# Second part of a convolution and spectral-filter kernel: filter parts as rows of the array, 64x64 quarters, and another order of half-steps

### What is the reference?

```python
# x: (32, 56, 56, 64). A sign-binarised 3x3 convolution, block-sparse attention values and a
# residual give tokens; a mixture of four spectral units then works along 3136 tokens:
def _stu_conv(phi, u, n):                       # phi: (L, 16) filters, u: (b, sl, 64)
    Vf = jnp.fft.rfft(phi, n=n, axis=0)         # n = 4096
    Uf_p = jnp.fft.rfft(u, n=n, axis=1)
    Uf_m = jnp.fft.rfft(u * sgn3, n=n, axis=1)
    U_plus = jnp.fft.irfft(Vf[None, :, :, None] * Uf_p[:, :, None, :], n=n, axis=1)[:, :sl]
    U_minus = jnp.fft.irfft(Vf[None, :, :, None] * Uf_m[:, :, None, :], n=n, axis=1)[:, :sl]
    return (U_plus, U_minus * sgn[None, :, None, None])
def _compute_spectral(u, sigma, phi, Mpp, Mpm):
    U_plus, U_minus = _stu_conv(phi, u, PADDED_SL)
    s = sigma ** SIGMA_POW
    out = jnp.einsum('btkd,k,kde->bte', U_plus, s, Mpp)
    return out + jnp.einsum('btkd,k,kde->bte', U_minus, s, Mpm)
# and three taps: out = out + einsum('btd,de->bte', u shifted by i, M_u[i])
```

### What does the change do?

The real and imaginary part of a frequency's spectrum become the 128 rows of the operand (64 channels each), so that the complex sum is formed inside one product: `products` does 64 products of 128 rows, 64 output rows and 64 columns a step, block s of frequencies on column half s of the array. `xd` has no zeros any more, and `pr` and `prt` are half as large. `transform_r` becomes 128 products of 64x64x64 a step on the four quarters of the array. `kernel_unit` makes 32 products of 64 output rows and 128 columns on two column halves instead of 8 of 128 and 256. `inverse_f2` keeps 8 products of 512 columns, with 64 rows each instead of 128. VectorE does 2 transposes of 128x1024 a step instead of 8 of 64x1024; the copies of transform and filters take 128 partitions. A half-step is now: transform of the next step, inverse, half of the products, two filter units; the PSUM banks are shared out anew (transform 0 to 3, filters and inverse 4 to 7, products 6 and 7). Both engines copy one bank of each filter unit. `idft` has 4 slots and `zr` 2. The instruction `pe.sem_inc(gate, 1)` is new; nothing waits for that semaphore.

```diff
-            gk_odd = p2("gk_odd", [P, 2 * F2, 2, C])
+            gk_odd = p2("gk_odd", [P, 2, 2 * F2, C])
-            xd = p2("xd", [P, F2, 2, 2, B])
-            pr = p2("pr", [P, 2, 2 * C, F2])
-            prt = p2("prt", [P, 2, C * B])
-            idft = p2("idft", [P, 2, 2, 2 * R])
+            xd = p2("xd", [P, 2, 2, F2, 2 * B])
+            pr = p2("pr", [P, 2, C, F2])
+            zr = p2("zr", [P, 2, B, C])
+            prt = p2("prt", [P, C * B])
+            idft = p2("idft", [P, 4, 2 * R])
-            zr = p2("zr", [P, B, C])
-        gk = (shared[:, :, :].rearrange("p k n -> p (k n)").rearrange("p (n g e) -> p n g e", g=2, e=C), gk_odd[:, :, :, :])
+        gk = (shared[:, :, :].rearrange("p k n -> p (k n)").rearrange("p (s n e) -> p s n e", s=2, e=C), gk_odd[:, :, :, :])
...
             def kernel_unit(half, u, bank):
-                for q in range(4):
-                    e = 8 * u + 2 * q
+                for q in range(8):
                     for n in range(2):
-                        last = nc.tensor.matmul(psum[:, bank + q // 2, (q % 2) * 4 * C:(q % 2 + 1) * 4 * C].rearrange("p (s g n) -> p s g n", s=2, g=2),
-                                                x_parts[:, n, e:e + 2, :].rearrange("p e d -> p (e d)"),
-                                                y_parts[:, half, n, :, :, :], start=n == 0, stop=n == 1)
+                        for g in range(2):
+                            last = nc.tensor.matmul(psum[g * C:(g + 1) * C, bank + q // 4, (q % 4) * P:(q % 4 + 1) * P].rearrange("p (s n) -> p s n", s=2),
+                                                    x_parts[:, n, 8 * u + q, :], y_parts[:, half, n, :, g, :], start=n == 0, stop=n == 1)
                 last.then_inc(kern_done, 1)
...
-                for n in range(8):
-                    pair = 8 * h + n
-                    last = nc.tensor.matmul(psum[:, n // 4, (n % 4) * P:(n % 4 + 1) * P], sa[:, k % 2, pair * P:(pair + 1) * P],
-                                            dft_rv[:, k % 2, :], start=True, stop=True)
-                last.then_inc(r_done, 1)
-            def products(j, k, banks):
+                pe.sem_inc(gate, 1)
+                for m in range(16):
+                    b = 16 * h + m
+                    for s in range(2):
+                        for g in range(2):
+                            last = nc.tensor.matmul(psum[g * C:(g + 1) * C, 2 * (m // 8) + s, (m % 8) * C:(m % 8 + 1) * C],
+                                                    sa[s * C:(s + 1) * C, k % 2, b * C:(b + 1) * C],
+                                                    dft_rv[s * C:(s + 1) * C, k % 2, g * C:(g + 1) * C], start=True, stop=True)
+                        if m % 8 == 7:
+                            last.then_inc(r_done, 1)
+            def units_copied(count):
+                pe.wait_ge(kern_ready, ACT_EARLY + count)
+                pe.wait_ge(kern_ready_dve, DVE_EARLY + count)
+            def has_units(j, k):
+                return not isinstance(j, int) or 4 * j + k < VLO - 2
+            def products(j, k, h):
                 v = 4 * j + k
-                if banks.start == 0:
+                if h == 0:
                     pe.wait_ge(xd_ready, 8 * v + 8)
-                    pe.wait_ge(kern_ready, 4 * len(early_act) + 24 * (2 * j + k // 2))
-                    pe.wait_ge(kern_ready_dve, 4 * len(early_dve) + 8 * (2 * j + k // 2))
-                for n in banks:
-                    due(pe, pr_ready, 8 * v + n - 3)
-                    for m in range(4):
-                        f2 = 4 * n + m
-                        last = nc.tensor.matmul(psum[:, n % 4, m * P:(m + 1) * P], xd_cols[:, f2, :],
-                                                gk_cols[k // 2][:, (k % 2) * F2 + f2, :], start=True, stop=True)
+                if has_units(j, k) or 4 * j + k == VLO - 2 and h == 0:
+                    units_copied(4 * v + 2 * h)
...
+                for n in range(2 * h, 2 * h + 2):
+                    for m in range(8):
+                        f2 = 8 * n + m
+                        for s in range(2):
+                            last = nc.tensor.matmul(psum[s * C:(s + 1) * C, 6 + n % 2, m * C:(m + 1) * C], xd[:, k % 2, s, f2, :],
+                                                    gk[k // 2][:, s, (k % 2) * F2 + f2, :], start=True, stop=True)
                     last.then_inc(prod_done, 1)
             def inverse_f2(j, k, h):
-                v = 4 * j + k - 2
-                if h == 0:
-                    pe.wait_ge(idft_loaded[k % 2], 32 * j + 16 * (k // 2))
-                pe.wait_ge(turned, 8 * v + 4 + 4 * h)
-                for n in range(2 * h, 2 * h + 2):
-                    due(pe, zr_ready, 4 * v + n - 1)
+                step_v, v, e = 4 * j + k, 4 * j + k - 2 + h, 1 - h
+                slot = (k - 2 + h) % 4
+                if e == 0:
+                    pe.wait_ge(idft_loaded[slot], 16 * j + (16 if k - 2 + h >= 0 else 0))
+                pe.wait_ge(turned, 2 * v + e + 1)
+                if has_units(j, k) or 4 * j + k == VLO - 2 and h == 0:
+                    units_copied(4 * step_v + 2 * h - 1)
+                else:
+                    pe.wait_ge(zr_ready, 4 * v + 2 * e)
+                pe.sem_inc(gate, 1)
+                for n in range(2 * e, 2 * e + 2):
                     for s in range(2):
-                        last = nc.tensor.matmul(psum[s * C:(s + 1) * C, 4 + n % 2, :], idft[:, k % 2, s, :], prt[:, s, n * BANKF:(n + 1) * BANKF],
-                                                start=True, stop=True)
+                        last = nc.tensor.matmul(psum[s * C:(s + 1) * C, 4 + n % 2, :], idft[s * C:(s + 1) * C, slot, :],
+                                                prt[s * C:(s + 1) * C, n * BANKF:(n + 1) * BANKF], start=True, stop=True)
                     last.then_inc(f2_done, 1)
-            def next_kernel(j, k, n):
-                if not isinstance(j, int) or 4 * j + k < VLO - 2:
+            def next_kernel(j, k, h, n):
+                if has_units(j, k):
+                    v = 4 * j + k
                     half = (k // 2 + 1) % 2
-                    if k % 2 == 0 and n == 0:
+                    if k % 2 == 0 and h == 0 and n == 0:
                         pe.wait_ge(y_loaded[half], 16 * (j + 1 + k // 2))
-                    if n == DVE_UNIT + 1:
-                        pe.wait_ge(kern_ready_dve, 4 * (len(early_dve) + 4 * j + k + 1))
+                    if n == 0:
+                        if isinstance(j, int) and v < 2 and 2 * v + h < 3:
+                            units_copied(max(2 * (2 * v + h) - 1, 0))
+                        else:
+                            pe.wait_ge(zr_ready, 4 * v + 2 * h - 4)
                     else:
-                        pe.wait_ge(kern_ready, 4 * (len(early_act) + 12 * j + 3 * k + n))
-                    kernel_unit(half, 4 * (k % 2) + n, 6)
+                        pe.wait_ge(pr_ready, 4 * v + 2 * h + 2)
+                    kernel_unit(half, 4 * (k % 2) + 2 * h + n, 4 + 2 * n)
...
             def step(j, k):
                 for h in range(2):
+                    if live(j, k, -1):
+                        transform_r(*((j, k + 1) if k < 3 else (j + 1, 0)), h)
+                    if live(j, k, 2 - h):
+                        inverse_f2(j, k, h)
                     if live(j, k, 0):
-                        transform_r(j, k, h)
-                        next_kernel(j, k, h)
-                    if live(j, k, 2):
-                        inverse_f2(j, k, h)
-                if live(j, k, 0):
-                    products(j, k, range(0, 2))
-                    next_kernel(j, k, 2)
-                    products(j, k, range(2, 6))
-                    next_kernel(j, k, 3)
-                    products(j, k, range(6, 8))
+                        products(j, k, h)
+                        next_kernel(j, k, h, 0)
+                        next_kernel(j, k, h, 1)
...
-            def copy_unit(half, u, count, bank):
+            def copy_unit(half, u, count, bank, banks):
                 dve.wait_ge(kern_done, count + 1)
-                for odd in range(2):
-                    unit = psum[odd * C:(odd + 1) * C, bank:bank + 2, :].rearrange("p t (m s g n) -> p s n g (t m)", m=2, s=2, g=2)
-                    for s in range(2):
-                        nc.vector.tensor_copy(gk[half][s * C:(s + 1) * C, :, :, C // 2 * odd + 4 * u:C // 2 * odd + 4 * u + 4],
-                                              unit[:, s, :, :, :]).then_inc(kern_ready_dve, 1)
-            for n in early_dve:
-                copy_unit(0, n, n, early_bank(n))
-            dve.wait_ge(xd_zeroed, 2)
+                for t in banks:
+                    nc.vector.tensor_copy(gk[half][:, :, :, 8 * u + 4 * t:8 * u + 4 * t + 4].rearrange("p s n e -> p (s n) e"),
+                                          psum[:, bank + t, :].rearrange("p (m n) -> p n m", m=4)).then_inc(kern_ready_dve, 1)
             def copy_x(j, k, h):
                 v = 4 * j + k
```

(143 more changed lines are left out.)

96 lines of the change are left out of this document (40 added, 56 removed).

### What does the profiler show before the change?

The page is one execution under the profiler, slowest core; times in us unless marked ns, Lnnn a source line. Parts: engine busy times, 40 slices in busy tenths (PEclk is TensorE's granted clock), DMA queues, the critical chain, the costliest instruction groups (busy, mean ns, idle before and its releaser), DMA issues.

```text
span 1544.5 us, 23666 instructions
## 1 busy us (share of the span) xinstructions
PE 1198.1 (78%) x8274; PEld 890.1 (58%) x8274; DVE 1037.6 (67%) x1359; ACT 843.2 (55%) x1335; POOL 297.9 (19%) x81
## 2 busy tenths in 40 slices
PE   2257467999999987699999999999999982865444
PEld 2256456777777764577777777777777750321111
DVE  5246856888988886377777777777777772733222
ACT  0025346777777774677777877777777750000000
POOL 1009405565656666000000000000000000000000
PEclk9997678999999998899999999999999995987677
DMA  9977244888898887554444444444444478999996
GB/s 209 149 190 205 84 93 155 210 208 228 220 233 222 217 211 178 121 174 119 117 102 108 111 109 111 113 117 118 118 118 119 116 196 184 377 326 321 313 299 215
DMA packets 191891, 275.41 MB, mean 178 GB/s; under 512 B 28097, under 2 KB 169681, under 8 KB 170129
## 3 DMA queue, kind: packets, MB, share of 16 engines
q1 hardware_dynamic: 186491, 271.89, 65.9%
q10 hardware_dynamic: 5356, 2.94, 0.9%
HBM read 153.17 MB, written 120.47 MB: 177 GB/s over the span
## 4 chain that ended last, share of the span: by engine, by line
PE 39%; DMA 24%; DVE 15%; issue 7%; ACT 6%; another core or an unknown queue 5%; SPq 4%; ACTq 0%; DVEq 0%
DVE prt L1100 8%; PE psum L781 8%; PE psum L811 7%; DMA zv<-inv_r_store 7%; DMA t_store<-x 7%; PE psum L672 5%; PE psum L731 5%; PE psum L797 3%; PE psum L854 3%; PE psum L702 3%; DVE gk_odd L1073 3%; DVE shared L1073 3%; DMA out_dram<-res_odd 2%; DMA out_dram<-res_ahead 2%
## 5 line engine op out<-in xcount | busy, mean ns | idle before, releaser
L1100 DVE STREAM_TRANSPOSE prt<-pr 64x1024 f32<-64x1024 f32 x256 | 317.4, 1240 | 49.9 <-PE psum L811 42.9
L854 PE MATMUL psum<-zv,idft_v_crop 128*98 128x512 f32 x256 | 136.0, 694 | 113.7 <-DMA zv<-inv_r_store 113.7
L1310 ACT COPY pr<-psum 128x512 f32<-128x512 f32 x256 | 144.6, 592 | 58.1 <-PE psum L797 57.3
L672 PE MATMUL psum<-y_parts,x_parts 105*128 105x256 bf16 x1024 | 134.6, 275 | 51.5 <-DVE gk_odd L1073 23.4
L854 PEld LDWEIGHTS psum<-zv,idft_v_crop 128*98 128x98 f32 x256 | 48.7, 196 | 201.5 <-issue 172.0
L731 PE MATMUL psum<-bits,conv_same 128*128 128x196 bf16 x768 | 143.0, 253 | 26.4 <-ACT convc L1264 23.1
L1087 DVE COPY xd<-psum 64x512 f32<-64x512 f32 x128 | 87.5, 684 | 110.3 <-PE psum L781 107.4
L731 PE MATMUL psum<-near,conv_next 128*128 128x196 bf16 x768 | 142.6, 253 | 0.0
L702 PE MATMUL psum<-u,dft_a_crop 98*128 98x512 f32 x256 | 127.4, 624 | 19.1 <-ACT spec_a L1255 19.1
L781 PEld LDWEIGHTS psum<-dft_rv,sa 128*128 128x128 f32 x1024 | 120.9, 194 | 33.4 <-DVE xd L1087 25.6
L672 PEld LDWEIGHTS psum<-y_parts,x_parts 105*128 105x128 bf16 x1024 | 97.9, 99 | 71.9 <-DVE shared L1073 26.6
(11 more groups left out here) (132 smaller groups left out, 1770.6 us busy)
## 6 DMA issues: line engine op xcount, KB each, us to landing
shared<-in_x SPq DMA_DIRECT2D x60, 784.0 KB
inv_r_store<-zr SPq DMA_DIRECT2D x128, 256.0 KB, 4.8
sa<-spec_a_store SPq DMA_DIRECT2D x31, 1024.0 KB, 6.3
spec_a_store<-spec_a SPq DMA_DIRECT2D x60, 512.0 KB, 9.3
zv<-inv_r_store SPq DMA_DIRECT2D x15, 2048.0 KB, 35.7
t_store<-x SPq DMA_DIRECT2D x32, 784.0 KB
res_odd<-t_store SPq DMA_DIRECT2D x16, 784.0 KB
out_dram<-res_odd SPq DMA_DIRECT2D x16, 784.0 KB
```

The source lines that it names most:

```text
L672: last = nc.tensor.matmul(psum[:, bank + q // 2, (q % 2) * 4 * C:(q % 2 + 1) * 4 * C].rearrange("p (s g n) -> p s g n", s=2, g=2), x_parts ...
L854: nc.tensor.matmul(psum[0:A, m % 8, :], idft_v_crop[:, n, :], zv[:, g, 8 * n:8 * n + 8, h, :], start=True, stop=True).then_inc(v_inverse, 1)
L1100: nc.vector.transpose(prt[g * C:(g + 1) * C, h, e * B:(e + C // 2) * B].rearrange("p (e b) -> p e b", b=B), pr[h * C:(h + 1) * C, (k - 1) ...
L1310: nc.scalar.copy(pr[:, k % 2, :, 4 * n:4 * n + 4], psum[:, n % 4, :].rearrange("p (m c) -> p c m", m=4)).then_inc(pr_ready, 1)
```

### What were the times without the change?

| | before |
|---|---|
| time, median of 3 runs | 1555.87 us |
| profiled execution, its own time | 1546.26 us |
| its span in the profile | 1544.5 us |
| TensorE matmuls busy | 1198.1 us (78%), 8274 records |
| TensorE weight loads busy | 890.1 us (58%), 8274 records |
| VectorE busy | 1037.6 us (67%) |
| ScalarE busy | 843.2 us (55%) |
| window 700 to 1000 us: TensorE / VectorE / ScalarE busy | 275.8 / 230.6 / 235.5 us |
| the same window: granted clock, DMA share | 1.00, 0.47 |

### What was predicted before the run?

TensorE was taken to bound the second part: a step of 18.2 us instead of 19.7 saves 1.5 us, 48 us in all, and shorter gaps near 10 us more, giving 1500 us, range 1440 to 1620.

### Faster or slower?

The kernel now needs 0.71% more time.

The changed kernel takes 1567.65 us (median of 20 runs, 1550.42 to 1586.98); the kernel before, timed 20 times as well, takes 1554.41 us. The ratio is 1.0071, 95% interval 1.0044 to 1.0099: slower by 0.7%, about 11 us. This ratio leaves out the executions that lie more than 1.5% above the fastest of their kernel, six of the changed one (the profiled one, of 1586.98 us, among them) and two of the other, which is why it is smaller than the quotient of the medians.

A forecast was written before the change was run, and what follows sets the result against it.

The forecast's parts named there:

- The mechanism that it forecast: Second part, TensorE: the products stream half as many columns, two column halves running at once; 1.5 us a step saved overall.
- TensorE bounds the second part: Second part: TensorE's matmuls fill 18.32 us of a 20 us stretch, VectorE 15.29, ScalarE 15.65; only TensorE sets the pace.
- Products of half the columns on two column halves at once save 3.9 us a step: Products of the second part: if column halves overlap at 64 columns as in the inverse, they fall by 3.9 us a step.
- More and smaller matmuls cost 5 ns each beyond their columns: Second part, TensorE: with 5 ns fixed for a 64-column record, a step takes 18.2 us instead of 19.7.
- The gaps get 0.3 us shorter: Second part: of the 1.7 us of TensorE gaps, 0.3 us a step go, near 10 us in all.
- The strongest way to slower: loads of weights go one at a time: Transform: small products do not overlap, 256 loads take 15 us instead of 4, kernel about 1900 us; slower in all 0.34.
- only pairs overlap in the transform: Transform, a milder case of the way to slower: the kernel ends near 1590 us; no chance of its own given.
- The first and third part stay: Outside the second part: the first and third part were to stay as they were, with no change in time.

### Why was the prediction wrong?

The prediction was 1500 us and faster; the kernel took 1567.65 us and is slower by 0.7%. The mechanism that it forecast is real. What it left out, the supply of instructions to TensorE, took back more than it gave. This main cause is measured: with the 128 small matmuls of a step's transform joined into 32 larger ones on the same columns, the kernel took 1456.67 us; with TensorE's loop written out and no matmul touched, it took 1526.18 us; with both, 1436.81 us. (Joined, the results stand where the copies do not expect them, so the first and the last of these runs measure time and are no working kernels.) That 1567.65 us lies inside the range of 1440 to 1620 is luck: the upper end was there for matmuls that do not overlap, and they did.

- **TensorE bounds the second part.** Right for the kernel before, where it was busy for 92% of a 20.0 us step. After the change its own instructions bound it, not its array.
- **Products of half the columns on two column halves at once save 3.9 us a step.** Right: half of the products take 2.08 us where they took about 3.9, a step 4.2 us instead of 7.7.
- **More and smaller matmuls cost 5 ns each beyond their columns: 5.1 us of transform, 4.5 of products, 4.8 of filters, 3.8 of inverse.** This erred to the dear side for the array. In undisturbed half-steps 128 records of the transform take 2.10 us, 16.4 ns each, and a filter pair 1.96 us; the half-step is 7.84 us (902.13 to 909.97 us between two starts of products), a step 15.7 us, not 18.2.
- **The gaps get 0.3 us shorter.** This is the step that failed. Idle time of TensorE grew from 1.6 to 3.8 us a step ((400 - 328.6) / 19 from 800 to 1200 us), and its busy time was 1.6 us a step longer than the undisturbed 15.7, as the clock was lower: it was granted 0.91 over this stretch instead of 1.00, with an inverse of 3.06 us instead of 1.93 behind a gap. Together that is 5.3 us a step, beside 4.3 us a step won. The number of instructions was counted as array time alone. It is also 68 KB of program a step, which the queue for instructions brings in blocks of 16 KB, and a loop of about 4,300 instructions, where the loop before, of about 1,150, stayed on the chip with no fetch at all from 800 to 1000 us.
- **The strongest way to slower: loads of weights go one at a time.** It did not happen: 4864 loads of the transform kept their path busy for 87.0 us, 18 ns each, not 58. Nor did only pairs overlap in the transform, which was to give 1590 us: four quarters run at once, at 16.4 ns a record. (By the prediction's own terms, 256 x (30 + 5) ns, that case makes the transform 3.8 us longer and ends near 1620 us, not 1590.)
- **The first and third part stay.** Wrong for the hand-over to the third: TensorE waited 40.08 us for its first operand instead of 23.00, as the last store is queued behind a load that waits for the store before it. Six variants of the changed kernel with the same order of stores (products joined, loop written out, or both) show 36.7 to 40.4 us, and from the last inverse to the end they take 271 to 285 us where the kernel before took 257. These 17 us alone are more than the 11 us that the kernel lost.

In the two profiles the second part, from the first transform to the last inverse, takes 661.5 us before and 665.2 us after; with the loop written out 624.0 us, with the transform joined 558.5 us, with both 528.4 us. So the change was worth 133 us of the second part where supply did not limit it, and supply took back 137 us. That the late store costs the end 17 us was read from the traces and not undone in a run of its own: the third part is limited by its transfers (0.93 DMA share), which may hide a part of it, and its length differs by 14 us among those six variants, which no run here explains.

### What carries over to other kernels?

Count the instructions of an engine's loop body before splitting its work: splitting for a better use of the array multiplies them, and when the body no longer stays on the chip, each block is fetched again in each round. Here bodies of about 1,150 and 1,450 instructions stayed, and bodies of about 2,000 and 4,300 did not. Look at the packets of the instruction queue in the steady stretch, and at "issue" gaps that lie inside a run of matmuls without a wait and drift from one round to the next. If the body cannot be kept small, write the loop out (41 us here, and with that the change gains), or put products of the same columns into fewer instructions in the stretch that uses them fastest (111 us here for the transform, in a run that left the results where the copies do not expect them).

### What did the runs show of the hardware?

- Four quarters of 64x64 run at once down to 16.4 ns for each f32 record of 64 columns (128 records in 2.10 us; a record of 128 columns on the whole array took 125 ns before the change). The page "TensorEngine Tiling (Array Packing)" of the Trainium skill, section "Key Properties", says that tiles load and multiply in parallel; the trace agrees.
- On the full width, products of few columns gained nothing: with all small products joined, 128 output rows and 64 columns took 118 ns a record, beside weight loads of 114 ns each, and 128 columns had taken 121 ns before the change.
- With the loop written out, a fetch of 16 KB took 0.90 to 1.25 us in most packets, yet the transform had a gap of 0.4 to 2.5 us at a block's edge: it uses 256 instructions in 2.1 us. At 4.2 blocks in a step of 18.5 us the supply was late in the transform; with the transform at a quarter of the instructions in the same time no gap was over 0.7 us.
- With the transform joined and the loop kept, TensorE stood idle for 3.2 to 4.8 us at each jump back and was granted the lower of its two clock levels (0.50) around it: 32 records took 3.5 to 3.8 us behind the gap and 2.06 us otherwise.
